# Attention with layer norms and experts on one core: bias matmuls on 128 rows, the context copy ahead of the first norm, and part of a key tile between two query passes

## The chip, the cores and the metric

The kernel runs on one core of a Trainium2 chip. Its engines are TensorE (matmuls), VectorE, ScalarE, GpSimd and SyncE (which here only issues DMAs); each works through its own queue in order, and they meet at semaphores. The metric is device time in microseconds of one execution, as the median of several runs.

## The reference

Eight batches of 512 tokens with 256 features go through one block with adaptive layer norms: linear attention with 32 heads of 8, then a mixture of 8 experts with the two best per token. Cut to what matters:

```
mod = (silu(c) @ wmod)            # six vectors of 256 per batch: sa, ca, ga, sb, cb, gb
h = layernorm(x) * (1 + ca) + sa
qkv = h @ Wqkv.T + Wqkv_b
a = einsum('bthd,bshd->bhts', q, k);  ctx = einsum('bhts,bshd->bthd', a, v)   # no softmax
g = groupnorm(ctx per head) * gn_w + gn_b
x = x + ga * (g @ out_w.T + out_b)
h = layernorm(x) * (1 + cb) + sb
x = x + gb * experts(h)           # 8 experts, 256 -> 1024 -> 256, silu(w1 h) * (w3 h), two best
```

As there is no softmax, the kernel forms k.T v once per batch (`ktv`) and multiplies the queries by it.

## The kernel before

**Two stages.** The attention stage works through the batches in a software pipeline of steps i = -1 to 9. In step i TensorE does, in this order: the transposes of `xn`, the first norm's output of batch i+1; the router's logits of batch i-2; the context of batch i (L462); the queries of i+1 (L480); the keys and values of i+1 (L514), in four tiles of 128 tokens; in between `averages()` of the group norm of batch i (L495), ahead of tile 1, and the `ranks()` of i-2 (L490), ahead of tile 3; the products over `kv` (L523); the projection of batch i (L529, L531); and the transposes of `h`, the second norm's output of i-1 (L545). Steps 2 to 5 are a loop, the others are written out. The expert stage follows from about 236 us: up and down products of one expert after another (L572, L584; L608 and L623 where a block has 128 rows), in which TensorE works nearly without a break.

**Three products for one.** [...] Where precision is wanted the kernel splits a matrix in a high and a low part (`hTh`, `hTl`; `wqh`, `wql`) and adds three products: high by high, low weights by high, high weights by low. The query loop runs over these three outside, over two output halves m and two halves k of the depth inside, so it has three passes of 4 matmuls of 512 columns; a key tile has 6 such matmuls. The low part `hTl` is VectorE's (L1003), and the third query pass waits for it. The first key tile waits for `hTf_r`, ScalarE's copy `hT`, which frees the PSUM banks; tiles 2 and 3 wait for `qT_r`, ScalarE's copy of the queries, for the same reason.

**The projection** `project(n)` fills a PSUM bank with two groups of 256 columns. Each group begins with a bias matmul of depth 2: the stationary operand is `both`, 2 x 128 ones, and the moving one `gao[:, i]`, whose two rows are the high and low part of ga * out_b. Then come the fp32 products `gT` by `owg` over the two halves of the depth, 4 passes:

```
pe.matmul(o, both[:, :], gao[:, bass.ds(i, 1), :], start=True, stop=False)
for k in range(KH):
    mm = pe.matmul(o, gT[:, k, j * P:(j + 1) * P], owg[:, k, :], start=False, stop=(k == KH - 1))
```

**ScalarE** in step i: copies of the transposes (`hTh`, `hT`, L704), `qT` (L711), `exponents(i-2)` for the router (L686), `second_norm(i-1)` to `h` and `first_norm(i+2)` to `xn` (both L661, four activations), then `gT` (L733): the context of batch i through the scale and shift of its group norm, which GpSimd has worked out (`gn_r`), and last `h2T` (L742), the copy of `h` transposed.

**VectorE** in step i: layer statistics (L840 to L848) of batches i-1 and i+2, `hTl`, the logits (L916), the context's statistics up to `chst` (L901 to L908), two best and routing (up to `mk`, L949, which `ranks()` waits for), the four `kv` tiles (L912), two steps over `h` (L1031, L1038), `routed(i-2)` (L957 to L972), and two updates of `X` (L1047), one behind each half of the projection.

**GpSimd** in step i: the reciprocal roots of both norms (`roots`, L1180 to L1186), the group norm's scale (L1191 to L1194), `owg` = out_w by ga (L1212), then eight scatters of the rows of batch i-2 (L1200), each started by an instruction of about a microsecond. Its first root of all starts at 8.23 us.

**The start.** The two rows of `gao` are written to DRAM and come back by a DMA that SyncE issues at 27.27 us. VectorE fills `both` at 9.53 and then idles until 13.70 us, waiting for `wqh`. GpSimd issues the load of `base`, which VectorE also wants at 13.7, at 1.51 us.

Of the kernel before, what the change touches and what calls it, by code (L numbers as in the profile page):

```python
# [16 lines left out]
P = 128  # L17
# [93 lines left out]
def adaln_moe_kernel(nc, x, modc_in, modb_in, attp, cst, we, out):  # L111
    _, CW = constants()
    ctx = ExitStack()
    with ctx:
        def sb(name, shape, dt=F32, stack=ctx):
            return stack.enter_context(nc.sbuf_tensor(name, shape, dt))
# [54 lines left out]
        gaol = sb("gaol", [B, D], F32R, stack=att)  # L171
        gao = sb("gao", [2, B, D], F32R, stack=att)
        both = sb("both", [2, P], F32R, stack=att)
        modb = [sb(f"modb{q}", [P, 3, D], stack=att) for q in range(2)]
# [68 lines left out]
        gv_l, gv_r = sem("gv_l"), sem("gv_r")  # L243
        gao_ld, o_ps, x1_r, x1_st = (sem(n) for n in ("gao_ld", "o_ps", "x1_r", "x1_st"))
        ln2_l, bn2, xn2_r, md_l, h2_r = (sem(n) for n in ("ln2_l", "bn2", "xn2_r", "md_l", "h2_r"))
# [78 lines left out]
        def _(sp):  # L324
# [22 lines left out]
            load_mod(0, 0)  # L347
            sp.dma_start(gao[:, :, :].bitcast(F32), gaoscr).then_inc(gao_ld, 16)
            sp.wait_ge(mb_ld, 16)
# [77 lines left out]
        def _(pe):  # L427
# [13 lines left out]
            def step(i, q):  # L441
# [30 lines left out]
                if nxt:  # L472
                    for n, (w, h_) in enumerate(((wqh, hTh), (wql, hTh), (wqh, hTl))):
                        for m in range(KH):
                            for k in range(KH):
                                if m == 0 and h_ is hTl:
                                    pe.wait_ge(hTl_r, (i + 1) * 2 + k + 1)
                                elif m == 0 and n == 0:
                                    pe.wait_ge(hT_r, (i + 1) * 2 + k + 1)
                                mm = pe.matmul(ps[4 + m][:, :], w[:, k, m * P:(m + 1) * P], h_[:, k, :],  # L480
                                               start=(n == 0 and k == 0), stop=(n == 2 and k == KH - 1))
                            if n == 2:
                                mm.then_inc(q_ps, 1)

                def ranks():
# [16 lines left out]
                if nxt:  # L502
                    for j in range(NJ):
                        if old and j == RAT:
                            ranks()
                        if cur and j == GAT:
                            averages()
                        if j == 0:
                            pe.wait_ge(hTf_r, (i + 1) * 2 + 2)
                        if j >= 2:  # L510
                            pe.wait_ge(qT_r, (i + 1) * 2 + j - 1)
                        for n, (h_, w) in enumerate(((hTh, wqh), (hTh, wql), (hTl, wqh))):
                            for k in range(KH):
                                mm = pe.matmul(ps[(0, 1, 4, 5)[j]][:, :], h_[:, k, j * P:(j + 1) * P],  # L514
                                               w[:, k, D:3 * D], start=(n == 0 and k == 0), stop=(n == 2 and k == KH - 1))
                        mm.then_inc(kv_ps, 1)

                    wait(pe, g_cp, i + 1)
                    for h in range(KH):
                        for j in range(NJ):  # L520
                            if h == 0:
                                pe.wait_ge(kv_r, (i + 1) * NJ + j + 1)
                            mm = pe.matmul(ps[6][:, h * P:(h + 1) * P], kv[:, j, h * P:(h + 1) * P],  # L523
                                           kv[:, j, D + h * P:D + (h + 1) * P], start=(j == 0), stop=(j == NJ - 1))
                    mm.then_inc(ktv_ps, 1)
# [127 lines left out]
        def _(act):  # L653
# [39 lines left out]
            def step(i, q):  # L693
# [20 lines left out]
                if prv:  # L714
                    if nxt:
                        wait(act, scat, 16 + (i - 2) * 128)
                        second_norm(i - 1, q)
                if cur and nx2:
                    first_norm(i + 2)
# [8 lines left out]
                if last and i == B + 1:  # L728
                    act.activation(spare[:, 7:8], c("ones")[:, 0:1], ACT.Silu)
                if cur:  # L730
                    act.wait_ge(gn_r, i + 1)
                    for h in range(KH):
                        act.activation(gT[:, h, :], ps[2 + h][:, :], ACT.Identity, bias=gns[:, 1, h:h + 1],  # L733
                                       scale=gns[:, 0, h:h + 1]).then_inc(gT_r, 1)
                if last and i == B - 1:
# [92 lines left out]
        def _(dve):  # L828
# [35 lines left out]
            dve.tensor_copy(trib[:, :], C[:, CW["before"][0]:CW["before"][0] + 2 * P]).then_inc(ini, 1)  # L864
            dve.tensor_copy(both[:, :], c("ones")[0:2, :])
            dve.tensor_copy(tokf[:, :], c("token")).then_inc(ini, 1)
            dve.wait_ge(ini, 2)
            dve.wait_ge(scat, 16)
# [292 lines left out]
        def _(pool):  # L1161

            pool.memset(spare[:, 0:1], 0.0).then_inc(hf_r, 2)
            pool.memset(spare[:, 1:2], 0.0).then_inc(y_r, 1)
            pool.memset(spare[:, 3:4], 0.0).then_inc(tp_ps, 1)

# [169 lines left out]
```

## Time and profile before

| | |
|---|---|
| time, median of 3 runs (lowest, highest) | 843.29 us (842.35, 844.58) |
| the profiled execution, its own time | 842.65 us |
| its span, first to last instruction | 841.0 us |
| mean granted TensorE clock, share of full | 0.973 |
| TensorE busy (weight loads apart) | 783.8 us, 93% |
| VectorE busy | 456.1 us, 54% |
| ScalarE busy | 323.4 us, 38% |
| GpSimd busy | 302.9 us, 36% |
| attention stage, to the first expert product | 236 us |
| projection (L529, L531), 8 batches | 12.8 + 38.8 us busy |

PE is TensorE, PEld its weight loads (they run beside its matmuls), DVE VectorE, ACT ScalarE, POOL GpSimd and SP SyncE; L531 is line 531 of the kernel. The span is shown in 40 slices of 21 us; a digit is a busy share in tenths, 9 for 90% or more. The busy time of a matmul is modelled and overlaps that of the next, so the cost of one is read from the distance of starts. In timelines, neighbours of one line are merged, with their number behind the x.

### The profile page before, as it was taken

To read this page: it belongs to the slowest core of one execution; us is meant where nothing else is said; L and a number is where in the kernel's file an instruction comes from. 1 tells how busy PE (TensorE), PEld (TensorE's weight loads), DVE (VectorE), ACT (ScalarE), POOL (GpSimd) and SP (SyncE) were. 2 spreads that over 40 slices of the span, in tenths; PEclk is the share of its full clock that TensorE was granted. 3 is DMA by queue.
4 is the path that set the end of the run, shared out by engine and by line. 5 is a ranking of instruction groups with operands and counts; after the bars stand their busy time and mean duration, and the time that the engine had idled before them with its cause. 6 is when DMAs were issued, how large, how long until landed. Compare 5 with 4: busy or idle time off the path is not lost.

```text
span 841.0 us, 13821 instructions
## 1 busy us (share of the span) xinstructions
PE 783.8 (93%) x4424; PEld 659.2 (78%) x4425; DVE 456.1 (54%) x1100; ACT 323.4 (38%) x530; POOL 302.9 (36%) x318
## 2 busy tenths in 40 slices
PE   5999999996389999998999999899999999999995
PEld 3767777774269898897889888788989889897985
DVE  4657777776846436434643654264455436434341
ACT  3543444423434426323532533263244425323240
POOL 1222555546652341524043251505143151333222
PEclk9999999997589999999999999999999999999998
DMA  9501222232576234533442362437147131332212
GB/s 355 200 1 44 97 96 89 89 109 90 202 208 177 63 56 126 121 69 70 144 108 45 77 165 63 67 97 176 31 81 189 50 48 32 45 54 56 44 33 23
DMA packets 44649, 81.80 MB, mean 97 GB/s; under 512 B 5778, under 2 KB 28634, under 8 KB 44354
## 3 DMA queue, kind: packets, MB, share of 16 engines
q0 software_dynamic: 16576, 26.30, 16.3%
q1 hardware_dynamic: 21124, 36.20, 13.2%
q10 hardware_dynamic: 6912, 18.88, 7.4%
q8 instruction: 15, 0.25, 0.1%
q14 instruction: 22, 0.18, 0.1%
HBM read 55.64 MB, written 26.10 MB: 97 GB/s over the span
## 4 chain that ended last, share of the span: by engine, by line
PE 81%; DVE 7%; issue 4%; ACT 3%; DMA 1%; POOL 1%; DVEq 0%; ACTq 0%; SPq 0%; POOLq 0%
PE ps L572 43%; PE ps L584 21%; PE ps L531 4%; PE ps L514 3%; PE ps L556 2%; PE ps L608 2%; PE ps L529 1%; DVE st L840 1%; PE ps L480 1%; ACT xn L661 1%; PE ps L462 1%; DMA rows<-xg 1%; DVE stc L901 1%; PE ps L523 1%; ACT gT L733 1%
## 5 line engine op out<-in xcount | busy, mean ns | idle before, releaser
L1259 POOL DMA_INDIRECT out<-ysb,rowid x67 | 106.2, 1585 | 332.2 <-DVE ysb L1126 295.6
L572 PE MATMUL ps<-xhi,whi 128*128 128x512 f32 x512 | 161.9, 397 | 6.7 <-issue 6.7
L787 ACT ACTIVATE sg<-ps 128x512 f32<-128x512 f32 x128 | 76.5, 598 | 224.8 <-PE ps L572 224.8
L572 PE MATMUL ps<-xhi,wlo 128*128 128x512 f32 x512 | 161.4, 396 | 0.0
L572 PE MATMUL ps<-xlo,whi 128*128 128x512 f32 x512 | 161.1, 395 | 0.0
L1109 DVE TENSOR_TENSOR hf<-ps,sg 128x512 f32<-128x512 f32 x128 | 88.5, 691 | 129.1 <-ACT sg L787 129.1
L584 PE MATMUL ps<-whi,hhi 128*128 128x256 f32 x512 | 144.6, 282 | 0.0
L584 PE MATMUL ps<-wlo,hhi 128*128 128x256 f32 x512 | 143.6, 280 | 0.0
L584 PE MATMUL ps<-whi,hlo 128*128 128x256 f32 x512 | 143.3, 280 | 0.0
L1098 DVE TENSOR_TENSOR hlo<-hf,hhi 128x512 fp32r<-128x512 f32 x128 | 88.5, 692 | 69.8 <-ACT hhi L766 69.8
L572 PEld LDWEIGHTS ps<-xhi,whi 128*128 128x128 f32 x512 | 95.4, 189 | 29.4 <-issue 7.7
L572 PEld LDWEIGHTS ps<-xlo,whi 128*128 128x128 f32 x512 | 96.4, 188 | 23.7
L572 PEld LDWEIGHTS ps<-xhi,wlo 128*128 128x128 f32 x512 | 96.4, 188 | 23.5
L766 ACT ACTIVATE hhi<-hf 128x512 fp32r<-128x512 f32 x128 | 80.9, 632 | 76.4 <-DVE hf L1109 75.7
L584 PEld LDWEIGHTS ps<-whi,hlo 128*128 128x128 f32 x512 | 96.5, 188 | 0.0
L584 PEld LDWEIGHTS ps<-wlo,hhi 128*128 128x128 f32 x512 | 96.3, 188 | 0.0
L584 PEld LDWEIGHTS ps<-whi,hhi 128*128 128x128 f32 x512 | 96.2, 188 | 0.0
L1246 POOL DMA_INDIRECT gbr<-gbscr,meta x67 | 69.1, 1032 | 31.9 <-issue 19.0
L1126 DVE SCALAR_TENSOR_TENSOR ysb<-ps,meta,gbr 128x256 f32<-128x256 f32 x67 | 31.5, 482 | 87.1 <-PE ps L584 81.6
L1200 POOL DMA_INDIRECT xg<-h,slot x56 | 57.0, 1018 | 53.1 <-DVE h L972 35.9
L979 DVE TENSOR_TENSOR wlo<-raw,whi 128x768 fp32r<-128x768 f32 x64 | 60.7, 954 | 1.2
L675 ACT ACTIVATE whi<-raw 128x768 fp32r<-128x768 f32 x64 | 52.4, 840 | 17.8 <-DVE wlo L979 17.8
(182 smaller groups left out, 898.3 us busy)
## 6 DMA issues: line engine op xcount, KB each, us to landing
raw<-we ACTq DMA_DIRECT2D x48, 384.0 KB, 3.7
rows<-xg SPq DMA_DIRECT2D x20, 512.0 KB, 3.8
raw<-we SPq DMA_DIRECT2D x16, 384.0 KB, 5.7
xg<-padt SPq DMA_DIRECT2D x8, 532.0 KB, 6.1
out<-X SPq DMA_DIRECT2D x8, 512.0 KB, 4.5
modb<-modscr SPq DMA_DIRECT2D x8, 384.0 KB, 3.9
X<-x SPq DMA_DIRECT2D x1, 2560.0 KB, 17.9
X<-x SPq DMA_DIRECT2D x3, 512.0 KB, 11.3
```

The source lines that it names most:

```text
L531: mm = pe.matmul(o, gT[:, k, j * P:(j + 1) * P], owg[:, k, :], start=False, stop=(k == KH - 1))
L572: mm = pe.matmul(ps[f % 2 * 2 + n_][:, :], a[:, at:at + P], b_[:, k, :], start=(k == 0 and a is hi and b_ is xhi), stop=(k == KH - 1 and b ...
L584: mm = pe.matmul(ps[4 + t][:, 0:D], a[:, f, t * P:(t + 1) * P], b_[:, at:at + D], start=(f == 0 and a is hhi and b_ is hi), stop=(f == NF ...
L675: act.activation(whi[dst][:, bass.ds(chunk * WC, WC)], raw[:, bass.ds(chunk * WC, WC)], ACT.Copy)\
L766: act.activation(hhi[:, f, :], hf[:, f % 2, :], ACT.Copy).then_inc(hi_r, 1)
L787: act.activation(sg[:, f % 2, :], ps[f % 2 * 2][:, :], ACT.Silu).then_inc(sg_r, 1)
L979: return dve.tensor_tensor(wlo[dst][:, bass.ds(chunk * WC, WC)], raw[:, bass.ds(chunk * WC, WC)], whi[dst][:, bass.ds(chunk * WC, WC)].bit ...
L1098: dve.tensor_tensor(hlo[:, f, :], hf[:, f % 2, :], hhi[:, f, :].bitcast(F32), ALU.subtract)\
L1109: dve.tensor_tensor(hf[:, f % 2, :], ps[f % 2 * 2 + 1][:, :], sg[:, f % 2, :], ALU.mult)\
L1200: pool.indirect_dma_start(xg, bass.IndirectOffsetOnAxis(ap=slots(b, q)[:, n:n + 1], axis=0), routed_rows(b, q)[:, n % NJ, :], None)\
L1246: pool.indirect_dma_start(gbr[:, t, :], None, gbscr, bass.IndirectOffsetOnAxis(ap=meta[:, t, E + 1:E + 2].bitcast(I32), axis=0))\
L1259: pool.indirect_dma_start(out, bass.IndirectOffsetOnAxis(ap=rowid[:, t:t + 1], axis=0), ysb[:, t, :], None, bounds_check=B * S - 1, oob_is ...
```

## The change

Three edits, and what they need. First, `both` and `gao` get 128 rows; rows 2 to 127 are filled with zeros at the start (VectorE fills `both`, GpSimd `gao`), and the DMA fills rows 0 and 1 of `gao`, behind a new wait. Second, on ScalarE the block that writes `gT` moves from behind `first_norm(i + 2)` to ahead of it; in the written-out last steps it passes `exponents` and a weight copy too. Third, TensorE's queries and keys become functions of the product number, and products 0 and 1 of key tile 0 are issued between the second and the third pass of the queries; their wait for `hTf_r` moves with them.

```diff
--- before.py
+++ after.py
@@ -169,8 +169,8 @@
         modr = sb("modr", [B, 5, D], stack=att)
         gaoh = sb("gaoh", [B, D], F32R, stack=att)
         gaol = sb("gaol", [B, D], F32R, stack=att)
-        gao = sb("gao", [2, B, D], F32R, stack=att)
-        both = sb("both", [2, P], F32R, stack=att)
+        gao = sb("gao", [P, B, D], F32R, stack=att)
+        both = sb("both", [P, P], F32R, stack=att)
         modb = [sb(f"modb{q}", [P, 3, D], stack=att) for q in range(2)]
         xn = sb("xn", [P, NJ, D], stack=att)
         hT = sb("hT", [P, KH, S], stack=att)
@@ -241,7 +241,7 @@
         c_ps, cs_l, cs_r, g_ps, g_cp, gn_l, gn_r, gT_r, owg_r = (
             sem(n) for n in ("c_ps", "cs_l", "cs_r", "g_ps", "g_cp", "gn_l", "gn_r", "gT_r", "owg_r"))
         gv_l, gv_r = sem("gv_l"), sem("gv_r")
-        gao_ld, o_ps, x1_r, x1_st = (sem(n) for n in ("gao_ld", "o_ps", "x1_r", "x1_st"))
+        gao_z, gao_ld, o_ps, x1_r, x1_st = (sem(n) for n in ("gao_z", "gao_ld", "o_ps", "x1_r", "x1_st"))
         ln2_l, bn2, xn2_r, md_l, h2_r = (sem(n) for n in ("ln2_l", "bn2", "xn2_r", "md_l", "h2_r"))
         t2_ps, h2T_r, l_ps, ro_l, dc_r, ex_r, mk_r, r_ps, rp_l, sl_r, scat = (
             sem(n) for n in ("t2_ps", "h2T_r", "l_ps", "ro_l", "dc_r", "ex_r", "mk_r", "r_ps", "rp_l", "sl_r", "scat"))
@@ -345,7 +345,8 @@
                              modscr[bass.ds(b, 1), :].broadcast_to([P, 3 * D])).then_inc(mb_ld, 16)
 
             load_mod(0, 0)
-            sp.dma_start(gao[:, :, :].bitcast(F32), gaoscr).then_inc(gao_ld, 16)
+            sp.wait_ge(gao_z, 1)
+            sp.dma_start(gao[0:2, :, :].bitcast(F32), gaoscr).then_inc(gao_ld, 16)
             sp.wait_ge(mb_ld, 16)
             load_mod(1, 1)
 
@@ -470,17 +471,30 @@
                     pe.wait_ge(ini, 1)
                     pe.wait_ge(wq_l, 1)
                 if nxt:
-                    for n, (w, h_) in enumerate(((wqh, hTh), (wql, hTh), (wqh, hTl))):
+                    def queries(n, w, h_, ready):
                         for m in range(KH):
                             for k in range(KH):
-                                if m == 0 and h_ is hTl:
-                                    pe.wait_ge(hTl_r, (i + 1) * 2 + k + 1)
-                                elif m == 0 and n == 0:
-                                    pe.wait_ge(hT_r, (i + 1) * 2 + k + 1)
+                                if m == 0 and ready is not None:
+                                    pe.wait_ge(ready, (i + 1) * 2 + k + 1)
                                 mm = pe.matmul(ps[4 + m][:, :], w[:, k, m * P:(m + 1) * P], h_[:, k, :],
                                                start=(n == 0 and k == 0), stop=(n == 2 and k == KH - 1))
                             if n == 2:
                                 mm.then_inc(q_ps, 1)
+
+                    def keys(j, ns):
+                        parts = ((hTh, wqh), (hTh, wql), (hTl, wqh))
+                        for n in ns:
+                            h_, w = parts[n]
+                            for k in range(KH):
+                                mm = pe.matmul(ps[(0, 1, 4, 5)[j]][:, :], h_[:, k, j * P:(j + 1) * P],
+                                               w[:, k, D:3 * D], start=(n == 0 and k == 0), stop=(n == 2 and k == KH - 1))
+                        return mm
+
+                    queries(0, wqh, hTh, hT_r)
+                    queries(1, wql, hTh, None)
+                    pe.wait_ge(hTf_r, (i + 1) * 2 + 2)
+                    keys(0, (0, 1))
+                    queries(2, wqh, hTl, hTl_r)
 
                 def ranks():
                     pe.wait_ge(mk_r, i - 1)
@@ -505,15 +519,9 @@
                             ranks()
                         if cur and j == GAT:
                             averages()
-                        if j == 0:
-                            pe.wait_ge(hTf_r, (i + 1) * 2 + 2)
                         if j >= 2:
                             pe.wait_ge(qT_r, (i + 1) * 2 + j - 1)
-                        for n, (h_, w) in enumerate(((hTh, wqh), (hTh, wql), (hTl, wqh))):
-                            for k in range(KH):
-                                mm = pe.matmul(ps[(0, 1, 4, 5)[j]][:, :], h_[:, k, j * P:(j + 1) * P],
-                                               w[:, k, D:3 * D], start=(n == 0 and k == 0), stop=(n == 2 and k == KH - 1))
-                        mm.then_inc(kv_ps, 1)
+                        keys(j, range(3) if j else (2,)).then_inc(kv_ps, 1)
 
                     wait(pe, g_cp, i + 1)
                     for h in range(KH):
@@ -715,6 +723,11 @@
                     if nxt:
                         wait(act, scat, 16 + (i - 2) * 128)
                         second_norm(i - 1, q)
+                if cur:
+                    act.wait_ge(gn_r, i + 1)
+                    for h in range(KH):
+                        act.activation(gT[:, h, :], ps[2 + h][:, :], ACT.Identity, bias=gns[:, 1, h:h + 1],
+                                       scale=gns[:, 0, h:h + 1]).then_inc(gT_r, 1)
                 if cur and nx2:
                     first_norm(i + 2)
                 if last and i == B:
@@ -727,11 +740,6 @@
                     high_chunks((3, 4))
                 if last and i == B + 1:
                     act.activation(spare[:, 7:8], c("ones")[:, 0:1], ACT.Silu)
-                if cur:
-                    act.wait_ge(gn_r, i + 1)
-                    for h in range(KH):
-                        act.activation(gT[:, h, :], ps[2 + h][:, :], ACT.Identity, bias=gns[:, 1, h:h + 1],
-                                       scale=gns[:, 0, h:h + 1]).then_inc(gT_r, 1)
                 if last and i == B - 1:
                     wait(act, scat, 16 + (i - 2) * 128)
                     second_norm(i - 1, q)
@@ -862,9 +870,11 @@
             dve.memset(padt[:, :, BAT:BAT + 1], 0.0)
             dve.memset(padt[:, :, TOK:TOK + 1].bitcast(I32), NOROW)
             dve.tensor_copy(trib[:, :], C[:, CW["before"][0]:CW["before"][0] + 2 * P]).then_inc(ini, 1)
-            dve.tensor_copy(both[:, :], c("ones")[0:2, :])
+            dve.memset(both[:, :].bitcast(F32), 0.0).then_inc(ini, 1)
+            dve.wait_ge(ini, 2)
+            dve.tensor_copy(both[0:2, :], c("ones")[0:2, :])
             dve.tensor_copy(tokf[:, :], c("token")).then_inc(ini, 1)
-            dve.wait_ge(ini, 2)
+            dve.wait_ge(ini, 3)
             dve.wait_ge(scat, 16)
             dve.wait_ge(a_ld, 16)
             dve.wait_ge(wq_h, 1)
@@ -1162,6 +1172,7 @@
 
             pool.memset(spare[:, 0:1], 0.0).then_inc(hf_r, 2)
             pool.memset(spare[:, 1:2], 0.0).then_inc(y_r, 1)
+            pool.memset(gao[:, :, :].bitcast(F32), 0.0).then_inc(gao_z, 1)
             pool.memset(spare[:, 3:4], 0.0).then_inc(tp_ps, 1)
 
 
```

## Rows read from the trace of the kernel before

**Rows 1.** The page: TensorE's busy tenths and its granted clock, 40 slices.

```profile
PE   5999999996389999998999999899999999999995
...
PEclk9999999997589999999999999999999999999998
```

**Rows 2.** TensorE's waits, 65 to 170 us: total, times, longest.

```profile
engine line waited for: us in total, times, longest us
PE ps L529 <- ACT gT L733: 3.3, 4, 0.8
```

**Rows 3.** Chain that ended last, step 4: start, duration, instructions.

```profile
129.94 2.06 ACT xn L661 x4
132.00 1.34 ACT gT L733 x2
```

**Rows 4.** TensorE's timeline, projection of step 3, then step 4: start, duration, line.

```profile
110.05 0.37 PE L529 MATMUL ps<-gao,both 2*128 x1 [0.83 <-ACT gT L733]
...
115.42 1.04 PE L545 MATMUL ps<-C,h 128*128 128x128 f32 x8
...
128.87 0.70 PE L514 MATMUL ps<-wqh,hTh 128*128 128x512 f32 x2
129.41 0.61 PE L514 MATMUL ps<-wql,hTh 128*128 128x512 f32 x2
...
130.32 2.33 PE L523 MATMUL ps<-kv 128*128 128x128 f32 x16
133.48 0.37 PE L529 MATMUL ps<-gao,both 2*128 x1 [0.83 <-ACT gT L733]
```

**Rows 5.** TensorE's timeline, from step 1, then from step 6.

```profile
54.42 1.56 PE L480 MATMUL ps<-hTl,wqh 128*128 128x512 f32 x4 [1.27 <-DVE hTl L1003]
...
57.33 0.39 PE L495 MATMUL ps<-chst,C 128*128 128x4 f32 x2
...
161.67 1.04 PE L545 MATMUL ps<-C,h 128*128 128x128 f32 x8
...
175.99 2.33 PE L523 MATMUL ps<-kv 128*128 128x128 f32 x16
178.25 0.38 PE L529 MATMUL ps<-gao,both 2*128 2x256 f32 x1
```

**Rows 6.** TensorE's timeline, short stretches: inside a projection group, and in the experts.

```profile
110.67 0.81 PE L531 MATMUL ps<-owg,gT 128*128 128x256 f32 x3
...
111.10 0.38 PE L531 MATMUL ps<-owg,gT 128*128 128x256 f32 x1
...
384.39 0.28 PE L623 MATMUL ps<-whi,hlo 128*128 128x256 f32 x1
384.51 0.28 PE L623 MATMUL ps<-wlo,hhi 128*128 128x256 f32 x1
```

**Rows 7.** VectorE's timeline, from step 1, then the end of step 3.

```profile
57.11 0.16 DVE L908 TENSOR_TENSOR chst<-msq,mvc 128x2 f32<-128x2 f32 x1
...
112.41 0.19 DVE L972 TENSOR_TENSOR h<-wt 128x32 f32<-128x32 f32 x1
...
115.74 0.69 DVE L1047 TENSOR_TENSOR X<-ps,X 128x512 f32 x1 [2.05 <-PE ps L531]
```

**Rows 8.** GpSimd's timeline, from the scatters of step 3 to step 4's `owg`.

```profile
113.43 1.07 POOL L1200 DMA_INDIRECT xg<-h,slot  x1 [6.10 <-DVE h L972]
...
126.02 0.26 POOL L1186 TENSOR_TENSOR nm<-nm,rs 128x8 f32<-128x8 f32 x1 [0.18 <-POOL rs L1182]
...
129.47 1.29 POOL L1212 TENSOR_TENSOR owg<-A,modb 128x512 f32<-128x512 f32 x1
```

**Rows 9.** TensorE's timeline, the projection of step 7 and what follows.

```profile
197.73 0.58 PE L529 MATMUL ps<-gao,both 2*128 2x256 f32 x1
...
206.36 1.04 PE L545 MATMUL ps<-C,h 128*128 128x128 f32 x8
```

**Rows 10.** GpSimd's timeline at the same time: its last scatter and next roots.

```profile
207.07 0.96 POOL L1200 DMA_INDIRECT xg<-h,slot  x1 [0.30 <-issue]
209.95 0.23 POOL L1180 TENSOR_SCALAR ve<-mv 128x4 f32<-128x4 f32 x1 [1.92 <-DVE nm L848]
```

## The prediction

> **What bounds the kernel now.** The page comes first: TensorE's busy slices are nearly all nines, at full granted clock, and the one dip lies in slices 9 to 11, about 190 to 250 us [rows 1]. The experts behind that dip are not edited. So whatever the change saves must be saved before 236 us, where the first expert product starts, and it arrives at the end one for one, because TensorE then works without a break to the end.
>
> Next the list of waits and the chain that ended last, cut to the attention stage. In step i=4 the chain leaves TensorE: it goes through ScalarE's four `xn` activations, then its two `gT` ones, then TensorE's first bias matmul [rows 3]. That is ScalarE's queue order: the context copy `gT` of batch i sits behind `first_norm(i + 2)`, which nobody needs yet. TensorE's timeline shows the price. In that step the last products over `kv` start at 130.32 and the bias matmul at 133.48, 3.16 later [rows 4]; in step 6, where there is no `first_norm`, the same two rows are 2.26 apart (175.99, 178.25) [rows 5]. So the order costs 0.90. The waits list counts four such waits, in steps 2 to 5 [rows 2].
>
> The projection follows. From the first bias matmul (110.05) to the first transpose behind it (115.42) are 5.37 us, for 4 bias matmuls and 16 fp32 passes of L531 [rows 4]. Passes in mid-group start 0.215 apart (two steps from 110.67 to 111.10) [rows 6], and 16 of them make 3.44. The four bias matmuls therefore cost 1.93, 0.48 each. A 128-row fp32r matmul of the same 256 columns costs 0.12 in the experts (384.39, 384.51) [rows 6]. The difference is the 2-row weight load: it starts only when the matmul ahead has run, and the L531 pass behind it is late in turn.
>
> **Part 1, bias matmuls on 128 rows.** Same count (4 per batch, 32 in all), same columns; `both` and `gao` are zero in rows 2 to 127. By the rows above a group becomes 0.12 + 4 x 0.215 = 0.98, four of them 3.92, and the saving is 5.37 - 3.92 = 1.45 per batch at full clock. What the trace of before does not show is this fp32r matmul between fp32 ones, all loads of full height. Lower bound of the switch, nothing: the fp32 `kv` products follow the fp32r key products without a step (129.41 to 130.32 is 0.91 for four, 0.23 each). Upper bound, the step of fp32r products right behind the small rank matmuls: 128.87 to 129.41 is 0.54 for two against 0.46, so 0.08 [rows 4]. That row has 8-column matmuls ahead of it, behind which little can be loaded early; a 256-column pass is much nearer to the plain case. I take 0.01, so 1.41 per batch, and keep 0.08 (1.13 per batch) for the range.
>
> [...]
>
> The filling: VectorE's memset of `both` (128 x 128) stands where VectorE next idles for `wqh`. GpSimd's memset of `gao` (128 x 2048) is the larger. Its nearest row is `owg`, 128 x 512 in 1.29 [rows 8]: an estimate of 5.2 at that rate as the upper bound, nothing as the lower. It starts near 1 us and its bound ends near 6.2; GpSimd's first root is wanted at 8.23, and `base`, whose load is issued behind it, at 13.7. SP's wait for it comes 20 us later. I count nothing, even at the bound.
>
> **Part 2, `gT` ahead of `first_norm`.** Without the `xn` row, `gT` starts at 129.94 in place of 132.00 [rows 3], and its group norm is done by then: `owg`, behind it on GpSimd, starts at 129.47 [rows 8]. `gT` ends near 131.4, and the projection could start at 133.48 - 0.90 = 132.58, so the 0.90 is gone. `first_norm` now stands behind `gT` and its wait for GpSimd and ends 2.1 after `gT`; TensorE wants `xn` only after a projection (3.9) that waits for the same `gT`, so the order can't bite at any lateness.
>
> What is late next? Two things, both nearly tied. *VectorE*: take step 3. With `gT` in time the projection runs from 109.15 to 113.1, and the second `X` update, 0.32 behind it, starts at 113.4 in place of 115.74. VectorE's routing ends at 112.60 and the first `X` update takes 0.69, so it is free at 113.3 [rows 7]. TensorE still decides, by 0.1. *GpSimd*: its eight scatters start 0.83 after the routing (113.43) and the roots behind them end at 126.28 [rows 8], 13.7 after the routing, whatever TensorE does. The routing will end 0.5 before the next step starts (112.6, 113.1), so the roots end 13.2 after its start; then four norms (2.06) and `gT` (1.43) bring `gT` to 16.8 with a little between. The projection could start 17.2 after the step's start in step 4 (115.42 to 132.58) [rows 4] and 16.6 in step 6 (161.67 to 178.25) [rows 5], which VectorE doesn't hold up. So `gT` is late again by 0 to 0.3 in steps 3 to 5; I take 0.17, in all 0.5. Step 2 has no scatters ahead of its roots, step 6 only half the roots. Sum of part 2: 4 x 0.90 - 0.5 = 3.1.
>
> **Part 3, key tile 0 between the query passes.** Four of the 24 key products (4 x 0.23 = 0.92) go ahead of the third query pass, the one that waits for `hTl`; the total is unchanged. The only long wait there is in step 1, 1.27 [rows 5]. The 0.92 go into it, but the next stop, `averages()` behind tile 0, waits for VectorE's `chst`, done at 57.27 [rows 7], and TensorE ran it at 57.33 [rows 5]. VectorE's work up to there doesn't depend on the moved products, so TensorE only waits later: worth nothing, at most 0.92. `q_ps` comes 0.92 later for ScalarE; key tile 2, the first to need `qT`, still has 8 products (1.8) between, and an activation of 512 columns takes 0.7. Nothing.
>
> **The last step.** In step 7 much of the projection runs at half clock: 197.73 to 206.36, 8.63 in place of 5.37 [rows 9]; three of the four groups are slow. With fp32 passes and bias at half clock (0.43, 0.24) a group is 1.96, so 3 x 1.96 + 0.98 = 6.9, a saving of 1.8. Behind it the chain needs GpSimd's roots. Its last scatter ends at 208.03 and the roots start at 209.95 [rows 10]; with 0.3 between instructions GpSimd can take at most 1.6. I count 1.6. `gT` passes `exponents` and a weight copy here, which come up to 1.4 later; their readers on VectorE stand behind the rank matmuls. I count nothing, 1.4 as the bound.
>
> **Sum.** 7 x 1.41 + 3.1 + 1.6 = 14.6 us. The profiled execution took 842.65 (span 841.0 and 1.65 around it): 828.0. The median of the three runs is 0.64 above that execution, so the forecast is 828.6.
>
> **The clock at the handover** is the largest unknown. How the half-clock stretches fall on the work will change with a shift of 15 us. The projection of step 7 (6.9 as counted, 7.8 or 3.9 at one level throughout), the context products before it and the first expert products behind it can each go either way. Capped by GpSimd as above, I allow 2 better and 3 worse.
>
> **Rivals.**
> A. *ScalarE or GpSimd takes the wait over*: `gT` is as late as today in steps 2 to 5, because roots and group norm come behind the unmoved scatters. Against it: the 13.7 leave `gT` at most 0.3 late. For it: three engines are within 0.4 of each other, and small gaps between instructions aren't in my sum. Then part 2 brings 0: 843.3 - 9.9 - 1.6 = 831.8. Chance 0.14.
> B. *The stall is not the row count but the load itself or the change of type*: bias matmuls cost the same at 128 rows and only part 2 is left, 843.3 - 3.1 = 840.2. Against it stand the 0.12 and the 0.08 above. Chance 0.07.
> C. *The split also pays*: `chst` comes earlier than I read, and step 1 gives 0.9 more, 827.7. Inside my case.
> D. *Slower*: TensorE meets VectorE's `hTl`, `chst` and `mk` waits with less work in between, and the granted clock falls inside the loop. Work at half clock takes double, so the kernel is slower once over 14.6 us of the loop's full-clock work, some 2 us in each of seven steps, runs at half; at 3 us in each it is 843.3 - 14.6 + 21 = 849.7. Against it: the same waits stand in the loop now, and the page has 9 in each of its slices [rows 1]. Chance 0.02.
>
> **How the numbers follow.** My case (824.5 to 831) has 0.75, A 0.14, B 0.07, D 0.02; 0.02 is left for what I don't see. The range, 824.5 to 833, holds my case with its clock bounds or the dearer switch (2.2 more in all), and A: somewhat over 0.8. About 0.3% (2.5 us) is what a measurement of this kernel can tell from no change; A and B (3.1) are beyond it. Faster 0.94, same 0.03, slower 0.03.
>
> **What the new profile would show.** Bias matmuls on 128 rows; four projection groups in 3.9 to 4.3 in place of 5.37; no or a short wait (under 0.3) for `gT` in steps 2 to 5; steps of 20.5 to 21.2 us; scatters right up to the roots, and `second_norm` waiting for those; the step-1 wait moved from `hTl` to `chst`; the first expert product near 221 in place of 236. Projection groups still 1.36 apart would prove B, `gT` waits still near 0.9 would prove A, and a first expert product near 221 with an unchanged end would mean that the experts gave it back.

## The result, and the profile after

The changed kernel takes 828.4 us (median of 4 runs, 827.57 to 829.34), the kernel before 843.87 on the same chip (842.35 to 844.58): ratio 0.9824, 95% interval 0.9806 to 0.9842. The forecast was 828.6, in a range of 824.5 to 833.0. The profiled execution took 827.57 (span 825.9), where that of before took 842.65 (span 841.0).

The page of the changed kernel, its TensorE and clock rows:

```profile
PE   5999999966499999999999999899999999999995
PEclk9999999986599999999999999999999999999998
```

The dip stands one slice earlier than in [rows 1]; behind it the rows differ from before in one slice, by a tenth. In numbers: the first expert product starts at 220.86 in place of 235.99, 15.13 earlier, and from there to the end are 605.04 us, before 605.01. So the whole gain is made in the attention stage. TensorE's timeline of steps 3 and 4, and the first bias matmul of step 5, to be read against [rows 4]:

```profile
101.32 2.33 PE L531 MATMUL ps<-kv 128*128 128x128 f32 x16
...
103.78 0.38 PE L537 MATMUL ps<-gao,both 128*128 x1
103.99 1.03 PE L539 MATMUL ps<-owg,gT 128*128 128x256 f32 x4
104.67 0.47 PE L537 MATMUL ps<-gao,both 128*128 x1
...
107.80 1.04 PE L553 MATMUL ps<-C,h 128*128 128x128 f32 x8
...
122.72 2.33 PE L531 MATMUL ps<-kv 128*128 128x128 f32 x16
...
124.83 0.38 PE L537 MATMUL ps<-gao,both 128*128 x1
...
145.90 0.38 PE L537 MATMUL ps<-gao,both 128*128 x1 [0.41 <-ACT gT L729]
```

Three things are to be seen. The projection takes 107.80 - 103.78 = 4.02 in place of 5.37. From the last products over `kv` to the first bias matmul are 2.46 in step 3 (101.32 to 103.78) and 2.11 in step 4, in place of 3.16; 0.17 of this is part 1's, as rows_only will show. Of the four waits for `gT` in steps 2 to 5 little is left: the last row has the longest, 0.41 in step 5. The steps' starts (first transposes behind each projection) give the table:

| | start of step 1 | steps 1 to 7, us each |
|---|---|---|
| before | 48.33 | 21.10, 22.98, 23.01, 23.44, 22.81, 21.96, 22.73 |
| after | 46.68 | 19.52, 20.55, 21.05, 21.05, 21.07, 20.46, 20.46 |

ScalarE in step 4 and GpSimd ahead of it, after:

```profile
121.27 2.08 ACT L669 ACTIVATE h<-X,nm,rs 128x256 f32 x4 [0.94 <-POOL nm L1197]
123.25 1.43 ACT L729 ACTIVATE gT<-ps,gns 128x512 f32<-128x512 f32 x2
124.58 0.59 ACT L669 ACTIVATE xn<-X,nm,rs 128x256 f32 x1
```

```profile
108.31 1.07 POOL L1211 DMA_INDIRECT xg<-h,slot  x1 [5.17 <-DVE h L982]
...
117.65 0.96 POOL L1211 DMA_INDIRECT xg<-h,slot  x1 [0.30 <-issue]
118.64 0.26 POOL L1191 TENSOR_SCALAR ve<-mv 128x8 f32<-128x8 f32 x1
119.09 1.67 POOL L1193 TENSOR_TENSOR rs<-ve,C 128x8 f32<-128x8 f32 x1 [0.18 <-POOL ve L1191]
120.94 0.20 POOL L1197 TENSOR_TENSOR nm<-nm,rs 128x8 f32<-128x8 f32 x1 [0.18 <-POOL rs L1193]
```

`gT` now runs ahead of `xn`. It stands behind the second norm (`h`), which waits 0.94 for GpSimd's roots, and GpSimd goes from its first scatter to them with no more than 0.3 between instructions, which for it is the pace of issue. It is the engine that is tied with TensorE here.

### The profile page after: what moved, and what is told of

Same layout as the page of the kernel before. It is cut to its first block, busy times and chain, and to the rows that moved or that the text cites. A ratio compares the mean times of both kernels' runs of the same rounds, so it can differ in the third digit from the quotient of the medians.

```text
span 825.9 us, 13823 instructions
## 1 busy us (share of the span) xinstructions
PE 769.6 (93%) x4424; PEld 658.7 (80%) x4425; DVE 457.6 (55%) x1101; ACT 323.6 (39%) x530; POOL 305.4 (37%) x319
## 3 DMA queue, kind: packets, MB, share of 16 engines
q1 hardware_dynamic: 21124, 36.20, 13.2%
## 4 chain that ended last, share of the span: by engine, by line
PE 78%; DVE 7%; issue 5%; POOL 4%; ACT 2%; DMA 1%; DVEq 0%; ACTq 0%; SPq 0%; POOLq 0%
PE ps L580 44%; PE ps L592 21%; PE ps L489 3%; POOL xg L1211 2%; PE ps L564 2%; PE ps L616 2%; PE ps L539 1%; DVE st L848 1%; PE ps L479 1%; DMA rows<-xg 1%; PE ps L531 1%; POOL rs L1193 1%; PE ps L463 1%; DVE h L1041 1%; PE ps L631 1%
```

## The experiments

Each run has the kernel before beside it on the same chip. "Start to bias" is short for the time from the last products over `kv` to the first bias matmul.

**rows_only: part 1 alone**, on the kernel before.

```diff
-        gao = sb("gao", [2, B, D], F32R, stack=att)
-        both = sb("both", [2, P], F32R, stack=att)
+        gao = sb("gao", [P, B, D], F32R, stack=att)
+        both = sb("both", [P, P], F32R, stack=att)
...
+            pool.memset(gao[:, :, :].bitcast(F32), 0.0).then_inc(gao_z, 1)
```

> Only the bias matmuls on 128 rows, with the filling that they need; ScalarE's order and the key tile stay as before. Theory (the parts work by themselves: the bias matmuls are cheaper everywhere, the order of gT takes one wait away): each projection is 1.35 to 1.55 us shorter, the wait for gT in steps 2 to 5 stays at 0.8, 11 to 12 us less in all, about 832. Rival (the gains need each other: as long as gT is late, ScalarE sets the step and a shorter projection is lost in that wait): the waits for gT grow by 1.4 and the kernel gains only in steps 0, 1, 6 and 7, about 6 us, 838. Rival (the height of the load is not the cause): no change, 843 to 844.

Measured: 831.93 against 842.94, ratio 0.9865 (0.9847 to 0.9884). The projection takes 4.00 to 4.02. Steps 1 and 6, which never waited for `gT`, are 1.56 and 1.55 shorter (19.54, 20.41); start to bias is 2.08 there in place of 2.26. So besides the 1.38 inside the projection, 0.18 is gained ahead of it. The `gT` waits stay and grow a little, up to 1.14, which costs part 1 something: steps 1 to 6 add up to 127.27 in place of 135.30, 8.0 less and not 6 x 1.54 = 9.2.

```profile
engine line waited for: us in total, times, longest us
PE ps L530 <- ACT gT L734: 3.7, 4, 1.1
```

**order_only: part 2 alone.**

```diff
+                if cur:
+                    act.wait_ge(gn_r, i + 1)
...
                 if cur and nx2:
                     first_norm(i + 2)
...
-                if cur:
-                    act.wait_ge(gn_r, i + 1)
```

> Only gT ahead of first_norm on ScalarE; bias matmuls on 2 rows, key tile undivided. Theory: the wait of 0.8 to 0.9 us in steps 2 to 5 goes and nothing takes its place, since the step is still 1.4 us longer than GpSimd needs: 3.4 to 3.6 us less, 840. Rival (VectorE or GpSimd takes the wait over at once): under 1.5 us less, 842 or more.

Measured: 838.88 against 842.94, ratio 0.9953 (0.9937 to 0.9969), 4.1 us. Steps 2 to 5 take 22.10, 22.20, 22.56 and 21.97: each 0.81 to 0.88 less than before. No wait for `gT` is left in them, start to bias is 2.26 throughout. Alone, the order removes its wait in all four steps: 3.4 in sum by the steps, where 3.4 to 3.6 were expected. What the medians have above that, 0.7, lies outside them and within the interval.

**split_only: part 3 alone.**

```diff
+                    pe.wait_ge(hTf_r, (i + 1) * 2 + 2)
+                    keys(0, (0, 1))
+                    queries(2, wqh, hTl, hTl_r)
...
-                        if j == 0:
-                            pe.wait_ge(hTf_r, (i + 1) * 2 + 2)
```

> Only the first two products of key tile 0 between the query passes. Theory (TensorE meets VectorE's chst and mk a few matmuls later anyway): within 0.5 us of before, 843.4 to 844.3; in step 1 the wait for hTl falls from 1.27 to about 0.4 and one of about 0.9 for chst appears. Rival (the 0.92 us of step 1 is kept, and short waits in the loop go too): 1 to 2 us less, 842 to 843.

Measured: 842.73 against 842.94, ratio 0.9991 (0.998 to 1.0003): nothing. (The expected 843.4 to 844.3 were counted from another chip's median of before; against the one beside it the run is within the 0.5.) Steps 1 to 6 add up to 135.29, before 135.30. In step 1 the wait has moved, as these rows of the changed kernel show it too, against 1.27 for `hTl` in [rows 5]:

```profile
52.77 1.58 PE L479 MATMUL ps<-hTl,wqh 128*128 128x512 f32 x4 [0.36 <-DVE hTl L1013]
...
55.67 0.38 PE L509 MATMUL ps<-chst,C 128*128 128x4 f32 x2 [0.85 <-DVE chst L918]
```

**rows_order: parts 1 and 2 together**, the changed kernel without the split.

> The changed kernel without the split of key tile 0: bias matmuls on 128 rows and gT ahead of first_norm. Theory (the split is worth nothing): 828 to 829, the changed kernel's time within 0.5. Rival (with the faster projection TensorE and VectorE are tied, and the split covers a wait for hTl in every step): 1 to 3 us above the changed kernel, 829.5 to 831.5.

Measured: 828.42 (827.32 to 829.96), ratio 0.9828 (0.981 to 0.9846), as good as the changed kernel's 828.4; its steps 1 to 6 add up to 123.63, those of the changed kernel to 123.70. No kernel of this study is faster than these two. The two parts add: 11.0 and 4.1 alone, and 15.1 against 14.5 measured here and 15.5 for the whole change on its own chip. Against rows_only on the same chip the order is worth 831.93 - 828.42 = 3.5, and by steps 2 to 5 of the two traces 3.6: on top of part 1 it brings as much as alone.

**rows32: the changed kernel with `both` and `gao` on 32 rows.** It tells whether only very few rows cost, or a larger height below the neighbours' too.

```diff
-        gao = sb("gao", [P, B, D], F32R, stack=att)
-        both = sb("both", [P, P], F32R, stack=att)
+        gao = sb("gao", [32, B, D], F32R, stack=att)
+        both = sb("both", [32, P], F32R, stack=att)
```

> The changed kernel with both and gao on 32 rows instead of 128 (rows 2 to 31 zero). Theory (a weight load is hidden only if it has the height of the matmuls around it): 32 rows stall as 2 rows do, projection groups 1.36 us apart, and the time is that of the new order alone, about 840. Rival (what stalls is a load of fewer rows than some small piece of the array, 32): groups 0.98 apart as with 128 rows, 828 to 829.

Measured: 839.19 against 842.75, ratio 0.9962 (0.9945 to 0.9979): the time of order_only. Steps 1 to 6 equal those of order_only within 0.02. TensorE's weight loads in a projection, first of rows32, then of the changed kernel:

```profile
108.96 0.19 PEld L539 LDWEIGHTS ps<-owg,gT 128*128 128x128 f32 x1
109.48 0.18 PEld L537 LDWEIGHTS ps<-gao,both 32*128 32x128 f32 x1 [0.33 <-issue]
109.79 0.73 PEld L539 LDWEIGHTS ps<-owg,gT 128*128 128x128 f32 x4
110.85 0.18 PEld L537 LDWEIGHTS ps<-gao,both 32*128 32x128 f32 x1 [0.33 <-issue]
```

```profile
104.43 0.19 PEld L539 LDWEIGHTS ps<-owg,gT 128*128 128x128 f32 x1
104.64 0.19 PEld L537 LDWEIGHTS ps<-gao,both 128*128 128x128 f32 x1
104.86 0.74 PEld L539 LDWEIGHTS ps<-owg,gT 128*128 128x128 f32 x4
105.62 0.19 PEld L537 LDWEIGHTS ps<-gao,both 128*128 128x128 f32 x1
```

The 32-row load is held back 0.33 us, the 128-row load in these rows not at all; groups are 109.48 to 110.85, 1.37 apart, against 104.64 to 105.62, 0.98. So 16 times the rows of the 2-row bias matmul buy nothing, and the step from there to equal height buys everything. `both` and `gao` always change together, so these runs don't separate the height of the load from that of the moving operand. The load whose rows are only a quarter of its neighbours' waits, and the one over the same 128 rows as they does not.

**pairs: the kernel before with the 2-row bias matmuls in twos.** All four stay, but the height changes four times in a projection, not eight.

```diff
+                    bias(n)
+                    bias(n + 2)
+                    for j in (n, n + 2):
+                        mm = group(j)
```

> The kernel before with 2-row bias matmuls, but in pairs: two bias matmuls into two PSUM banks, then two groups of fp32 passes, twice a batch, so that the height of the loads changes 4 times a batch instead of 8. The first X update can then start only near the end of the projection. Theory (each change of height costs, not each short load): the two bias matmuls of a pair start 0.12 apart, and the projection takes about 5.37 - 2 x 0.4 = 4.5 to 4.7 us from first bias matmul to first transpose. Rival (each 2-row load costs by itself): they start 0.3 apart and the projection stays at 5.2 to 5.4.

Measured: 836.13 (a single run); the projection takes 4.61. TensorE's timeline:

```profile
107.43 0.49 PE L527 MATMUL ps<-gao,both 2*128 x2 [0.82 <-ACT gT L743]
107.86 1.99 PE L533 MATMUL ps<-owg,gT 128*128 128x256 f32 x8
109.78 0.50 PE L527 MATMUL ps<-gao,both 2*128 x2
110.21 1.99 PE L533 MATMUL ps<-owg,gT 128*128 128x256 f32 x8
112.04 0.27 PE L555 MATMUL ps<-C,h 128*128 128x128 f32 x1
```

Two 2-row matmuls in a row are done in 0.49 together, 0.11 after each other. From 5.38 to 4.61 with four changes fewer is 0.19 a change; part 1 removes eight and gains 1.54, 0.19 each too. This is a mean over going down and coming back up, which always come in pairs here; how the 0.38 of a pair divides isn't shown. The price belongs to the change of height, not to the short load: a kernel that must keep 2 rows can have half of the gain per batch (0.77 of 1.54) by grouping alone. The whole time, 6.6 below before, holds more than that: by the traces steps 1 to 6 gave 4.6, and 2.2 came in step 7, whose projection took 6.49 in place of 8.63, and where the clock falls differently from one execution to the next (this step took 22.73 in the kernel before and 21.32 in split_only).

**pool_before and pool_after: a 1 us multiplication more on GpSimd per step**, ahead of the roots, in the kernel before and in the changed one. It writes to a buffer that nobody reads.

```diff
+        scr = sb("scr", [P, KH * D], stack=att)
...
+                if cur and nxt:
+                    pool.tensor_tensor(scr[:, :].rearrange("p (k d) -> p k d", k=KH), ow, ow, ALU.mult)
```

> The kernel before with one more GpSimd multiplication of 128 x 512 (about 1.3 us, its result unused) ahead of the roots of steps 0 to 6. Theory (GpSimd has 1.67 us to spare there before second_norm would wait): within 0.7 us of before, 843.5 to 844.5. Rival (GpSimd is already on the path): 3 to 5 us more, 847 to 849.

> The changed kernel with the same extra GpSimd multiplication ahead of the roots of steps 0 to 6. Theory (in steps 3 to 5 the chain scatters, roots, second norm, h, routing now sets the length of the step): each of these steps grows by 0.9 to 1.4 us, 2.7 to 4.2 in all, 831 to 832.6. Rival (VectorE and TensorE set the step and GpSimd still has slack): under 0.8 us more, below 829.3.

Measured: before with it 844.28, ratio 1.0017 (1.0001 to 1.0033); changed with it 833.9, ratio 0.9897 (0.9868 to 0.9926). So 1 us of GpSimd cost little before (0.2%; 1.5 us, where 0.7 at most was expected) and costs 5.5 us now (by the two ratios, each against before on its own chip, 6.2): it has become a bound. But that was more than the 2.7 to 4.2 expected, and steps 3 and 4 grew by 2.34 and 2.69 (23.39, 23.74), not by 1. VectorE and GpSimd of that run, step 3:

```profile
96.51 0.18 DVE L940 TENSOR_TENSOR fc<-mx,alg 128x32 f32<-128x32 f32 x1
...
96.72 1.74 DVE L940 TENSOR_TENSOR fc<-mx,alg 128x32 f32<-128x32 f32 x1
```

```profile
97.35 1.05 POOL L1219 TENSOR_TENSOR scr<-A 128x512 f32<-128x512 f32 x1
```

The same VectorE instruction takes 0.18 once and 1.74 once, and the long one ends at 98.46, when GpSimd's multiplication does (98.40). It begins 0.63 before the multiplication is shown to, while GpSimd still issues a scatter; what held it in that stretch the trace doesn't tell. In step 4 it is not `fc` but the instruction ahead of it (`dl`, L939) that takes 1.65, again until the multiplication ends. In step 5, and in step 6 too, it is `gnt`; in step 5 the multiplication runs from 144.46 to 145.52:

```profile
144.57 0.98 DVE L997 TENSOR_TENSOR gnt<-gst 128x2 f32<-128x2 f32 x1
```

The probe cost GpSimd 1 us and in steps 3 and 4 VectorE's routing 1.5 more, and GpSimd's scatters wait for that. It was no clean measurement.

**pool_write: the same 1 us on GpSimd, with nothing read.**

```diff
+                if prv and nxt:
+                    pool.memset(scr[:, :].bitcast(BF16), 0.0)
```

> The changed kernel with an extra GpSimd instruction ahead of the roots as before, in steps 1 to 6, but a memset of about 0.9 us, which reads nothing, in place of the multiplication. With the multiplication one of VectorE's small operations (fc) took 1.74 us instead of 0.18 in steps 3 and 4, and these steps 23.4 and 23.7. Theory (that hold-up, not GpSimd's lateness alone, made them so long, and it takes a GpSimd instruction that reads): fc stays at 0.18, steps 3 to 5 are 21.6 to 22.1, the kernel takes 830 to 831.5. Rival (lateness of GpSimd alone, whatever the instruction does): steps 3 and 4 above 23, about 833.5.

Measured: 832.01, ratio 0.9865 (0.9845 to 0.9886). VectorE and GpSimd in step 3, then VectorE in step 6, where the memset runs from 163.70 to 164.67:

```profile
97.29 0.18 DVE L940 TENSOR_TENSOR fc<-mx,alg 128x32 f32<-128x32 f32 x1
...
98.24 0.17 DVE L997 TENSOR_TENSOR gnt<-gst 128x2 f32<-128x2 f32 x1
```

```profile
97.90 0.96 POOL L1219 MEMSET scr<- 128x1024 bf16 x1
```

```profile
163.58 1.12 DVE L948 CAST ixf<-ix 128x8 f32<-128x8 uint32 x1
```

`fc` is back at 0.18, but it ends before the memset begins, so it tells nothing of the two side by side. `gnt` does: it lies inside the memset and takes 0.17, where it took 0.98 beside the multiplication. The memset isn't harmless to all of VectorE either: in step 6 a type cast that takes 0.17 elsewhere takes 1.12, until the memset ends, and in step 5 0.45. In steps 3 and 4 the memset holds nothing of VectorE's by more than 0.07, and these steps are the clean ones: 22.03 and 22.00, 0.98 and 0.95 longer than in the changed kernel, for a filling of 0.96. The whole time is above the 830 to 831.5 expected, because steps 5, 6 and 7 grow too, by 0.87, 0.58 and 0.31. That is GpSimd's chain of scatters, roots and group norm setting steps 3 and 4 one for one; in step 2, which has no scatters ahead of its roots, nothing is lost (20.53). Both inputs of `gnt` are `gst` in SBUF; the multiplication, beside which it took 0.98, reads SBUF too, and the memset, beside which it took 0.17, reads nothing.

**owg_once: does that collision cost the changed kernel anything itself?** In it `owg` now runs beside VectorE's multiplication `h` (L1041), which takes 1.88, 1.77 and 1.89 in steps 3 to 5 in place of 1.22 (the 1.69 and 1.50 in the expectation below are not what the trace has). The run computes `owg` for batch 0 only and leaves out the later batches' factor; so rows `x` differ from batch 1 on, and with them the routing and the experts' tiles. Its whole time, 853.05, is no measure of the change; only the steps are.

```diff
+                    if isinstance(i, int) and i == 0:
+                        pool.tensor_tensor(owg[:, :, :], ow, modb[q][:, 0:1, :].broadcast_to([P, KH, D]), ALU.mult)\
+                            .then_inc(owg_r, 1)
+                    else:
+                        pool.memset(spare[:, 2:3], 0.0).then_inc(owg_r, 1)
```

> The changed kernel, but GpSimd computes owg for batch 0 alone; the other batches use it as it stands, so their projection carries batch 0's factor ga, and GpSimd only signals with a one-column memset. In the changed kernel VectorE's first multiplication over h takes 1.88, 1.69 and 1.50 us in steps 3 to 5 instead of 1.22, while owg runs on GpSimd beside it. Theory (the two hold each other up, and it costs time now that owg has moved onto that multiplication): it is 1.22 again, and steps 3 to 5 fall from 21.05 to about 20.6 to 20.8, 0.8 to 1.3 us in all, 827 to 827.7. Rival (the stretch falls into VectorE's slack ahead of the X update): the steps stay at 21.05, 828 to 828.6.

Measured, VectorE of the changed kernel, then of this one:

```profile
123.53 1.77 DVE L1041 TENSOR_TENSOR h<-h,modb 128x1024 f32<-128x1024 f32 x1
```

```profile
123.55 1.22 DVE L1041 TENSOR_TENSOR h<-h,modb 128x1024 f32<-128x1024 f32 x1
```

The multiplication is short again, but steps 3 to 5 take 21.08, 21.04 and 21.05, as before it, and the first expert product starts at 221.04 (220.86). The theory that this collision holds the steps up falls: VectorE has the half microsecond to spare there.

**step7: the wait that is left.** In the last step the changed kernel waits 1.97 for `gT`, because the group norm on GpSimd stands behind all eight scatters of batch 4:

```profile
179.77 0.96 POOL L1211 DMA_INDIRECT xg<-h,slot  x1 [0.30 <-issue]
180.74 0.83 POOL L1202 TENSOR_TENSOR gnt<-gnt,C 128x2 f32<-128x2 f32 x1
```

```profile
184.22 0.58 PE L537 MATMUL ps<-gao,both 128*128 128x256 f32 x1 [1.97 <-ACT gT L729]
...
190.84 1.04 PE L553 MATMUL ps<-C,h 128*128 128x128 f32 x8
```

The run lets six of them go ahead of the group norm and two behind it, and one of the next batch's later.

```diff
-SPLIT = 6
+SPLIT = 5
+EARLY = 6
...
+                    scatter(i - 3, 1 - q, EARLY)
...
+                elif isinstance(i, int) and i == B - 2:
+                    scatter(i - 2, q, 0, EARLY)
```

> The changed kernel with GpSimd's queue of the last two steps rearranged: six of the eight scatters of batch 4 in step 6, then group norm and owg of batch 7, then the other two scatters, then the roots of batch 6; and five instead of six scatters of batch 5 ahead of the roots of batch 7. In the changed kernel TensorE waits 1.97 us for gT in step 7, since that group norm stands behind all eight scatters. Theory (the wait is real but VectorE's h, which needs the second norm of batch 6, stands ahead of the X updates and ends as late): the wait falls below 0.6 us, the projection ends 1 to 1.5 us earlier, the X updates don't, and the kernel stays at 828 to 829.5. Rival (GpSimd's scatters cost this kernel the whole wait): 1.3 to 2 us less, 826.4 to 827.1.

Measured: 829.62 (827.87 to 831.0), ratio 0.9836 (0.9816 to 0.9856): not faster than 828.4.

```profile
183.96 0.56 PE L538 MATMUL ps<-gao,both 128*128 128x256 f32 x1
...
193.09 1.09 PE L554 MATMUL ps<-C,h 128*128 128x128 f32 x8 [3.03 <-DVE h L1049]
```

```profile
188.44 2.07 ACT L670 ACTIVATE h<-X,nm,rs 128x256 f32<-128x256 f32 x4 [4.20 <-POOL nm L1198]
```

The wait ahead of the bias matmul is gone, but from the step's start that matmul comes only 1.1 earlier (12.73 in place of 13.84), because TensorE's rank matmuls ahead of it wait for VectorE's `mk` until 183.57. The new order has put `owg` beside VectorE's routing, and two small comparisons (`oh`) ahead of `mk`, 0.29 together in the changed kernel, now take 1.37, until `owg` ends:

```profile
181.80 1.37 DVE L954 TENSOR_TENSOR oh<-C,ixf 128x32 f32<-128x32 f32 x2
```

```profile
181.84 1.28 POOL L1224 TENSOR_TENSOR owg<-A,modb 128x512 f32<-128x512 f32 x1
```

So the collision that cost nothing in owg_once costs 1.1 at this place. The two scatters behind the group norm put the roots off, the second norm waits 4.20 for them, and TensorE gets it back as 3.03 ahead of the next transposes: the projection ends later and not 1 to 1.5 earlier. Step 6 has grown by 0.58 besides (21.04 against 20.46). In neither order did GpSimd's work leave TensorE unhindered in this step.

## Why the prediction was right

**Part 1.** Forecast 1.41 per batch. The projection gave 1.37 (5.38 to 4.01) and the first bias matmul, no longer held behind the `kv` products, 0.17 more: 1.54, 10.8 for seven batches against 9.9. In the trace the two fp32 matmuls of a group are four rows (`x4` at L539), the passes of the prediction, and the F32R bias matmul is one (`x1` at L537). The switch between fp32r and fp32 costs about what was taken, next to nothing (0.98 a group). The load behind the 8-column rank matmuls, from which the prediction took its bound of 0.08, starts 0.02 ahead of its matmul in the kernel before (128.85, 128.87), the next one 0.22 ahead (129.19, 129.41). The cause, as the prediction had it, "the 2-row weight load: it starts only when the matmul ahead has run", is right in its effect; rows32 and pairs show what sets it: not how few the rows are but that their number differs from the neighbours' (2 and 32 against 128 were tried), at about 0.19 a change. The 0.17 was missed because the price was read from the first bias matmul on, and its own stall lies ahead of it. Rival B is out, by rows_only (11.0 us). The fillings were hidden: VectorE's took 0.17, and GpSimd's 1.80 against the bound of 5.2.

```profile
0.95 1.80 POOL L1175 MEMSET gao<- 128x2048 f32 x1
```

**Part 2.** Forecast 3.6 less 0.5 for a late `gT`. From the last `kv` products to the first bias matmul it came to 2.09, 2.46, 2.11 and 2.73 in steps 2 to 5, where 2.09 is undisturbed: late by 1.0 in all, twice the 0.5, with steps 3 (0.37) and 5 (0.64) past the stated "0 to 0.3"; and the wait of 0.41 in step 5 is past the 0.3 that the new profile was to show. By this count, with 1.54 a batch credited to part 1, part 2 brought 2.5. The runs divide it otherwise: part 1 alone loses 1.2 in steps 1 to 6 to longer `gT` waits (8.0 of 9.2), and the order on top of it brings 3.6, not 3.1. Only the sum of the two is firm. The mechanism was the one named: in step 4 GpSimd's roots end at 121.14, 13.3 after the step's start (forecast 13.2), and `gT` at 124.68, 16.9 (forecast 16.8). Small gaps pushed step 5 over, as the prediction warned for rival A. Rival A itself, part 2 worth nothing, is out: rows_only, which is that case, takes 831.93 (forecast for A: 831.8), and rows_order on the same chip 828.42.

**Part 3.** Forecast nothing; split_only gives 0.2, with no difference inside its interval, and rows_order equals the changed kernel. The 1.27 for `hTl` became 0.36 and 0.85 for `chst`. Rival C is out.

**Step 7.** Forecast 1.6 (1.8, capped by GpSimd). Up to the end of step 6 the change had gained 13.25, at the first expert product 15.13: 1.9 came here. The projection takes 6.62 in place of 8.63 (forecast 6.9), with half-clock groups 1.92 apart (forecast 1.96; 0.98 at full clock), at a granted clock of 0.50 from 184.2 to 188.0. It starts 13.84 after the step does, before 14.10: the context products ahead of it happened to run at full clock (1.96 in place of 3.24; granted clock 1.00 from 174.3 to 176.2, before 0.59 from 187.2 to 190.5), but that went into the wait of 1.97 for `gT`, which was not forecast. The argument looked at GpSimd behind the projection and not at its scatters ahead of the group norm. Behind the projection 0.4 is given back. How this step's half-clock work falls differs from one execution to the next: in split_only, which changes neither the step's work nor its waits, it took 21.32 in place of 22.73. So 1.9 is this execution's number, and how much of it repeats stays open.

**The sum.** Forecast 9.9 + 3.1 + 1.6 = 14.6, measured by the profile 10.8 + 2.5 + 1.9 = 15.2 (15.13 at the first expert product), by the medians 15.5. The errors of parts 1 (0.9 too little) and 2 (0.6 too much) partly cancelled. That 828.4 lies within 0.2 of the forecast time is luck in part: the gain was 0.8 more than the 14.7 between 843.29 and 828.6, and the median of before came out 0.6 above 843.29. The range's lower end doesn't follow from its own terms either: 828.6 less 2 for the clock, and 0.9 for rival C, is 825.7 and not 824.5. Rival D is out: the granted clock is 1.00 from 45 to 165 us in both profiles.

## What to carry to other kernels

A matmul over 2 or 32 rows between 128-row ones was not cheap here (groups 1.37 apart against 0.98): pad its operands with zeros to the neighbours' height where memory allows (here that gave 11.0 us of 843), or put the short ones side by side, so that the height changes less often (0.77 a batch in pairs). Issue on a shared queue what the next engine wants first (`gT`) and what is wanted a step later (`xn`) behind it. When two engines are within 0.3 us of each other, compute which comes next before counting a gain, and look in the probe's own trace for what it did to the neighbours before reading a slack from it: the multiplication held up VectorE in steps 3 to 6, the memset in steps 5 and 6. A reordering does the same: step7 moved `owg` onto VectorE's routing.

## What the runs showed of the hardware

- Each change of operand height on TensorE, between 128 rows and 2 or 32, costs about 0.19 us at full clock in the mean of down and up (projection 5.38 with 2 and with 32 rows, 4.61 in pairs, 4.01 with 128); the waiting shows on the weight-load engine as 0.33 of idle time ahead of the short load.
- A VectorE multiplication with both inputs in SBUF (`gnt`), 0.16 long, took 0.98 until GpSimd's multiplication beside it ended (pool_after), and 0.17 inside a GpSimd memset of the same length (pool_write). A VectorE type cast, 0.17 long, took 1.12 until such a memset ended (pool_write, step 6). In this kernel a probe of the first kind cost 5.5 us, of the second 3.6.
